# Key and query loads in half as many, longer transfers, and projection and routing steps woven in earlier

### What does this kernel compute?

```python
h = tok(x)                                              # embedding plus a low-rank term
h = h + sparse_attention(layernorm(h), ...)             # keys: the 307 most important tokens of a batch
h = h + moe_of_8(layernorm(h), ...)                     # top 2 of 8 experts, and a shared one
h = h + causal_latent_attention(layernorm(h), ...)      # all 1024 keys, causal
h = h + moe_of_32(layernorm(h), ...)                    # top 4 of 32 experts

att = einsum('bhqd,bhkd->bhqk', q, k) * SCALE           # the attention of either layer, in the main
att = softmax(where(mask, att, -inf))
y = einsum('bhqk,bhkd->bhqd', att, v) @ w_proj
```

### What does the change do?

Each unit's loads become six instead of twelve: one transfer fills 32 partitions (two products of parts, two parts next to each other in DRAM or one part read twice). The weights' columns are ordered on the host so that a row's four heads lie next to each other in DRAM, and layer 0's selected keys get a DRAM tensor of their own with 307 columns and lie densely in `ks`; a row of one partition is then 8 KB in one piece (2,456 bytes for layer 0's keys), where it was four pieces of 2 KB (614 bytes). The woven steps begin two key groups (six attention steps) ahead of the last unit instead of at its start, with four or five more attention steps ahead of the first `xtr` and, in layer 1, six more ahead of `xrank`.

```diff
-QPART = [0, 0, 1, 1, 0, 2]
-KPART = [0, 1, 0, 1, 2, 0]
+QPART = [(0, 1), (0, 0), (1, 2)]
+KPART = [(0, 1), (1, 2), (0, 0)]
...
-def weave(seq, at, gap, steps):
+def weave(seq, at, extra, steps):
     out = seq[:at]
-    for i, s in enumerate(steps):
-        out.append(s)
-        out += seq[at + i * gap:at + (i + 1) * gap]
-    return out + seq[at + len(steps) * gap:]
+    for s in steps:
+        n = extra.get(s, 0)
+        out += seq[at:at + n] + [s] + seq[at + n:at + n + 1]
+        at += n + 1
+    return out + seq[at:]
...
+        ks_of = [ks[:].rearrange("p a h t -> p a (h t)")[:, :, 0:G4 * TOPK].rearrange("p a (h t) -> p a h t", h=G4), ks[:]]
...
+        kd0 = nc.dram_tensor("k_parts_selected", [3, B, D, TOPK], BF16, kind="Internal").ap()
...
-        seq1 = weave(seq1, seq1.index(("scores", NU - 1, 0, 0)), 1, project_steps(0) + route_steps(0))
+        seq1 = weave(seq1, seq1.index(("scores", NU - 2, PLANS[1].ne - 2, 0)),
+                     {("xtr", 0, 0, 0): 5, ("xrank", 0): 6}, project_steps(0) + route_steps(0))
...
-        seq0 = weave(seq0, seq0.index(("scores", NU - 1, 0, 0)), 1, project_steps(0))
+        seq0 = weave(seq0, seq0.index(("scores", NU - 2, PLANS[0].ne - 2, 0)), {("xtr", 0, 0, 0): 4}, project_steps(0))
...
-            def load(layer, u, a):
...
-                        sp.dma_start(dst[16 * r:16 * r + 16, a, :, 0:w],
-                                     rows_[u, :, :, 0:w])\
-                          .then_inc(qk_in[layer][a], 16)
...
+            def load_two(layer, u, r, src, dst, parts_):
+
+                both = src.rearrange("s b (g r j) t -> s (b g) r (j t)", g=G4, j=G4)[:, u]
+                first, second = parts_
+                if first == second:
+                    both = both[first:first + 1].broadcast_to([2, HD, both.shape[2]])
+                else:
+                    both = both[first:second + 1]
+                sp.dma_start(dst[32 * r:32 * r + 32, u % 3, 0:both.shape[2]], both).then_inc(qk_in[layer][u % 3], 16)
+
+            def load(layer, u):
+
+                for r in range(3):
+                    load_two(layer, u, r, qd, qs[:].rearrange("p a h t -> p a (h t)"), QPART[r])
+                    load_two(layer, u, r, (kd0, kd)[layer], ks[:].rearrange("p a h t -> p a (h t)"), KPART[r])
...
-            for r in range(6):
-                load_group(0, r)
+            load(1, 0)
             store_pieces(NPC0 + 9, 7, q1, NPC0)
-            for r in range(6):
-                load_group(1, r)
+            load(1, 1)
...
+    def head_rows(w):
+        return w.reshape(w.shape[:-1] + (G4, G4, HD)).swapaxes(-1, -2).reshape(w.shape)
...
-        "wq": A(L0_attn_wq).T, "wk": A(L0_attn_wk).T, "wv": A(L0_attn_wv).T, "wo": A(L0_attn_wo).T,
+        "wq": head_rows(A(L0_attn_wq).T), "wk": head_rows(A(L0_attn_wk).T), "wv": A(L0_attn_wv).T, "wo": A(L0_attn_wo).T,
```

More of the change, by code:

```diff
@@ L535, in first_loads @@
                 sp.wait_ge(dve_left, 1)
-                load(0, 0, 0)
-                load(0, 1, 1)
+                load(0, 0)
+                load(0, 1)
             def clear_rows(i):
@@ L560, in attention_dma @@
                     sp.wait_ge(p_free[layer], steps.plan.ne * (v - 2) + 2)
-                    load(layer, v, v % 3)
+                    load(layer, v)
                     mrow(v - 1)
@@ L568, in q0 @@
                 b, i = divmod(i, 6)
-                return (qd, b, i // 2, (i % 2) * QW, QW) if i < 4 else (kd, b, i - 4, 0, TOPK)
+                return (qd, b, i // 2, (i % 2) * QW, QW) if i < 4 else (kd0, b, i - 4, 0, TOPK)
             store_pieces(0, NPC0 // B, q0, 0)
@@ L1640, in scores @@
                         hd = 2 * pair + j
-                        mm = pe.matmul(ps[0:n, 2 * pair + j, 0:w], ks[0:QROWS + 1, a, hd, c * chunk:c * chunk + n],
+                        mm = pe.matmul(ps[0:n, 2 * pair + j, 0:w], ks_of[layer][0:QROWS + 1, a, hd, c * chunk:c * chunk + n],
                                        qs[0:QROWS + 1, a, hd, qh * QW + q0:qh * QW + q0 + w],
@@ L1675, in max_scores @@
                     if i == 0:
-                        pe.wait_ge(qk_in[of][a], 192 * (v // 3) + 192)
+                        pe.wait_ge(qk_in[of][a], 96 * (v // 3) + 96)
                     bank = ring_bank(at)
@@ L1680, in max_scores @@
                         mm = pe.matmul(ps[:, bank, j * w:(j + 1) * w], qs[0:QROWS, a, hd + j, qt * P:(qt + 1) * P],
-                                       ks[0:QROWS, a, hd + j, k0:k0 + w], start=(j == 0),
+                                       ks_of[of][0:QROWS, a, hd + j, k0:k0 + w], start=(j == 0),
                                        stop=not diagonal, skip_group_check=True)
@@ L2035 @@
         "loraB": np.tile(np.pad(A(L0_tok_lora_B).T, ((32 - R, 0), (0, 0))), (TQ, 1)),
-        "wq": A(L0_attn_wq).T, "wk": A(L0_attn_wk).T, "wv": A(L0_attn_wv).T, "wo": A(L0_attn_wo).T,
+        "wq": head_rows(A(L0_attn_wq).T), "wk": head_rows(A(L0_attn_wk).T), "wv": A(L0_attn_wv).T, "wo": A(L0_attn_wo).T,
         "wi1": A(L0_attn_wi1).T, "wi2": A(L0_attn_wi2).T,
-        "bq": A(L0_attn_bq).reshape(KD, P).T, "bk": A(L0_attn_bk).reshape(KD, P).T,
+        "bq": head_rows(A(L0_attn_bq)).reshape(KD, P).T, "bk": head_rows(A(L0_attn_bk)).reshape(KD, P).T,
         "bv": A(L0_attn_bv), "bo": A(L0_attn_bo),
@@ L2047 @@
         "wq_lat": A(L1_attn_wq_lat), "wk_lat": A(L1_attn_wk_lat), "wv_lat": A(L1_attn_wv_lat),
-        "wq_heads": A(L1_attn_wq_heads), "wk_heads": A(L1_attn_wk_heads), "wv_heads": A(L1_attn_wv_heads),
+        "wq_heads": head_rows(A(L1_attn_wq_heads)), "wk_heads": head_rows(A(L1_attn_wk_heads)), "wv_heads": A(L1_attn_wv_heads),
         "w_proj": A(L1_attn_w_proj), "b_proj": A(L1_attn_b_proj),
```

### Where does the old version spend its time?

The page is one execution under the profiler, slowest core; times in us unless marked ns, Lnnn a source line. Parts: engine busy times, 40 slices in busy tenths (PEclk is TensorE's granted clock), DMA queues, the critical chain, the costliest instruction groups (busy, mean ns, idle before and its releaser), DMA issues.

```text
span 1014.7 us, 15887 instructions
## 1 busy us (share of the span) xinstructions
PE 824.3 (81%) x5248; PEld 483.8 (48%) x5248; DVE 666.4 (66%) x1615; ACT 505.2 (50%) x793; POOL 375.5 (37%) x437
## 2 busy tenths in 40 slices
PE   2779789999899777974699999999977499998800
PEld 1345233333476554632244444444534388988700
DVE  3895767777347778696988888888454533346523
ACT  2233166676644786351146666666654156665500
POOL 7677300000007545675122221222117773065065
PEclk9989689999979999997789999999979599999955
DMA  5106925232432343137647666685006799799553
GB/s 150 25 32 123 199 54 78 42 56 28 135 108 80 110 131 100 40 124 140 110 63 160 142 138 114 122 159 146 2 1 257 296 298 286 242 302 283 176 165 103
DMA packets 133216, 135.01 MB, mean 133 GB/s; under 512 B 13936, under 2 KB 116624, under 8 KB 131984
## 3 DMA queue, kind: packets, MB, share of 16 engines
q1 hardware_dynamic: 124032, 107.77, 42.5%
q0 software_dynamic: 9104, 26.23, 8.8%
HBM read 74.03 MB, written 65.82 MB: 138 GB/s over the span
## 4 chain that ended last, share of the span: by engine, by line
PE 53%; DVE 12%; POOL 12%; DMA 8%; issue 7%; ACT 4%; SPq 4%; DVEq 0%; POOLq 0%; ACTq 0%
PE ps L1658 10%; PE ps L1680 9%; PE ps L1641 8%; PE ps L1596 6%; PE ps L1607 5%; POOL sorted_x L814 4%; DMA ks<-k_parts 3%; POOL sorted_x L787 3%; POOL oN L870 3%; PE ps L1583 3%; SPq L517 2%; PE ps L1668 2%; PE ps L1714 2%; DVE mA L930 2%; PE ps L1685 1%
## 5 line engine op out<-in xcount | busy, mean ns | idle before, releaser
L1333 ACT ACTIVATE arena<-ps 128x1024 f32<-128x1024 f32 (+5 forms) x288 | 240.8, 881 | 162.3 <-PE ps L1641 161.0
L1680 PE MATMUL ps<-ks,arena 96*128 96x307 bf16 (+4 forms) x640 | 183.8, 337 | 28.8 <-DMA ks<-k_parts 19.3
L1641 PE MATMUL ps<-arena,ks 97*128 97x512 bf16 (+5 forms) x576 | 154.8, 354 | 5.1 <-DMA arena<-mT 4.9
L930 DVE TENSOR_REDUCE mA<-ps 128x1 f32<-128x512 f32 (+3 forms) x216 | 135.4, 666 | 29.1 <-PE ps L1685 20.2
L1658 PE MATMUL ps<-arena 128*32 128x512 f32 (+5 forms) x1152 | 135.0, 541 | 1.6 <-POOL arena L756 0.5
L1680 PEld LDWEIGHTS ps<-ks,arena 96*128 96x128 bf16 x640 | 57.6, 99 | 155.3 <-issue 48.0
L930 DVE TENSOR_REDUCE mbf<-ps 128x1 bf16<-128x307 f32 x256 | 103.5, 472 | 25.3 <-PE ps L1680 24.7
L1263 DVE COPY tail<-wbig 128x512 f32 x128 | 55.6, 435 | 82.4 <-issue 49.2
L870 POOL DMA_INDIRECT oN<-sorted_y,wk_sb x64 | 62.0, 969 | 95.8 <-DMA sorted_y<-tail 67.1
L754 POOL TENSOR_TENSOR post<-eps 128x1 f32<-128x1 f32 x64 | 12.4, 194 | 195.2 <-ACT arena L1333 195.2
L1596 PE MATMUL ps<-tail 128*128 128x128 f32 x512 | 69.7, 280 | 8.5 <-ACT tail L1532 5.0
(11 more groups left out here) (223 smaller groups left out, 1405.4 us busy)
## 6 DMA issues: line engine op xcount, KB each, us to landing
ks<-sorted_x SPq DMA_DIRECT2D x64, 256.0 KB, 3.9
sorted_y<-tail SPq DMA_DIRECT2D x64, 256.0 KB, 3.1
sorted_x<-wk_sb SPq DMA_DIRECT2D x10, 1280.0 KB, 9.1
arena<-q_parts SPq DMA_DIRECT2D x96, 128.0 KB, 5.3
wbig<-in_e_w SPq DMA_DIRECT2D x8, 1024.0 KB
q_parts<-arena SPq DMA_DIRECT2D x16, 384.0 KB, 3.0
ks<-k_parts SPq DMA_DIRECT2D x48, 128.0 KB, 7.6
sorted_x<-wk_sb SPq DMA_DIRECT2D x2, 1792.0 KB, 11.6
```

The costliest lines, as they stand in the source:

```text
L930: nc.vector.tensor_reduce(o, ps[:, bank, 0:per * w].rearrange("p (j k) -> p j k", j=per), AX.X, ALU.max).then_inc(free[bank], 1)
L1333: nc.scalar.activation(pT[0:n, g % 2, 2 * pair:2 * pair + 2, 0:w], ps[0:n, 2 * pair:2 * pair + 2, 0:w], ACT.Exp).then_inc(p_in[layer], 1)
L1641: mm = pe.matmul(ps[0:n, 2 * pair + j, 0:w], ks[0:QROWS + 1, a, hd, c * chunk:c * chunk + n], qs[0:QROWS + 1, a, hd, qh * QW + q0:qh * QW ...
L1680: mm = pe.matmul(ps[:, bank, j * w:(j + 1) * w], qs[0:QROWS, a, hd + j, qt * P:(qt + 1) * P], ks[0:QROWS, a, hd + j, k0:k0 + w], start=(j ...
```

### How long did it take before?

| what | before |
|---|---|
| median of three runs | 1023.63 us |
| profiled execution, its own time | 1016.43 us |
| its span, first to last instruction | 1014.7 us |
| mean granted TensorE clock | 0.916 of full speed |
| busy: TensorE (PE) / VectorE (DVE) / ScalarE (ACT) / GpSimd (POOL) | 81% / 66% / 50% / 37% |
| loads of query parts (`arena<-q_parts`) | 96 of 128.0 KB, median 5.3 us to landing |
| loads of key parts (`ks<-k_parts`), layer 1 | 48 of 128.0 KB, median 7.6 us |
| loads of key parts, layer 0 | 48 of 38.4 KB, median 4.7 us |

### What did the forecast say?

TensorE was taken to set the pace inside both attentions, leaving gains only at their edges: 11 us and 4 us at the starts, 5 and 3 at the ends, 23 in all, 1023.6 - 23 = 1000.6; predicted 1001 us, between 987 and 1014.

### Faster or slower?

Change in run time: +24.5%.

The changed kernel takes 1268.48 us (median of 4 runs, 1266.36 to 1271.54), the kernel before 1022.02 us beside it: a ratio of 1.245, 95% interval 1.2395 to 1.2505. The profiled execution took 1266.36 us (span 1264.6) at a mean granted clock of 0.827, against 0.916 before.

What follows compares the result with a forecast made beforehand.

Steps and rivals of the forecast that it cites:

- shorter loads at the starts of both attentions: Starts of both attentions, where TensorE stands: fewer issues and longer rows save 11 us in layer 1, 4 in layer 0.
- an earlier weave: Ends of both attentions: woven steps begun six steps earlier save 5 us in layer 1 and 3 us in layer 0.
- the term by which longer rows make a load shorter: Exposed load at layer 1's start: rows of 8 KB instead of 2 KB save a third of the transfer, 3 us.
- The third: Layer 1's exposed loads: the estimated share of a transfer saved by rows of 8 KB, 3 us.
- The way to "slower": Both attention starts: 192 long rows fill DMA engines worse than 768 short; loads take twice 10 us, about 1036 us; chance 0.04.
- The sentence that a faster load changes nothing inside the attentions: Inside both attentions TensorE sets the pace, busy 206.1 of 208.0 us, so faster later loads gain nothing.
- 6 forecast: Layer 1's first load: about 2.6 us saved by half the issues and 3 us by the transfer, 6 us counted.
- 4 forecast: Layer 0's attention start: twelve fewer issues release batch 1's held-back stores some 5 us earlier, of which 4 count.
- The second load's 5 us: Start of layer 1's attention: the second load, whose last transfer took 9.63 us, saves 5 us.
- the waits that the forecast named: Ends of both attentions: TensorE's longest waits, 4.6 us for normalized rows, 7.5 us for routing's hits, shortened by earlier woven steps.

### Why was the prediction wrong?

The forecast was 1001 us, some 2% faster, from shorter loads at the starts of both attentions (15 us) and an earlier weave (8 us). Measured were 1268.5 us, 24.5% slower.

**The main cause.** The new transfers list their source as 2 parts by 16 rows, with the 2 outermost, and so run on two of the 16 DMA engines: a load alone moved 53 GB/s at a DMA share of 0.13, and a load's last transfer took some 30 us where it had taken about 10. With the 16 rows put outermost, and rows, partitions, transfers and woven steps as in the change, the kernel took 1021.6 us instead of 1268.5, and a load's 1.57 MB moved in 7.9 us (200 GB/s), in a window with a DMA share of 0.97.

**The step that failed** is the term by which longer rows make a load shorter: rows of 8 KB instead of 2 KB were to save a third of a transfer, 3 us for an exposed load. It looked at the length of a row and at the number of issues, and took for granted that a transfer stays spread over the DMA engines as before. The new source's outermost dimension, 2, decided that, and the last transfer of a load went from 10 to 30 us. The direction followed from it. The third was a guess with no row behind it, and on 16 engines a good one: with the 16 rows outermost and the weave of before, the last transfer of layer 1's first load took 7.05 us instead of 10.37.

**The way to "slower" was named, but for another reason and priced for the wrong place.** The prediction said that long rows might fill the engines worse. The length of the rows was not the reason: with the 16 outermost, the same rows filled the engines to 0.97. The price was two exposed loads at twice their 10 us, for 1036 us; that is 1.2% above the time before, so even this sum lay within 2%, and none stood behind the chance of 0.04 for slower. A load's last transfer became three times as long, and, the larger part, it came out of hiding in every later unit. The sentence that a faster load changes nothing inside the attentions, where TensorE was busy for 206.1 of 208.0 us, is true of faster loads only. A unit of layer 1 took 29.8 us before (the chain passes the same VectorE step at 550.33, 580.14 and 609.95 us). In the changed kernel a later load is issued some 12 us after a unit's first maxima (712.05 after 699.68 us), when its buffer comes free, and 34 us of issues and transfers pass before the next unit's first maxima (745.92): the unit took 46.2 us. TensorE's waits for loads and for stores stuck behind them rose from 22 to 236 us.

**The clock added its part.** In 15 us in which TensorE stood for a load it was granted 0.50 of full speed, the lower of its two levels. Over most of layer 1's attention, standing between units, it had 0.84 on average where it had 0.98 before, and its busy time in the whole kernel rose by 42 us for the same work.

**The starts were worth about 9 us, not 15, once the engines were filled.** With the loads on 16 engines and the old weave the kernel gained 9.4 us (1010.25 against 1019.70). The first load of layer 1 landed 5.4 us sooner after its first issue (6 forecast): 2.1 us from the issues and 3.3 from the transfer. And layer 0's first scores came 4.2 us earlier (126.0 against 130.2 us; 4 forecast). The second load's 5 us did not come: TensorE's second wait there, 4.6 us long (18.2 in two waits, 13.6 the longest), stayed at 4.6 us. The load is no longer its cause: its last packet ended 6 us before TensorE went on (492.4 and 498.7 us). What is, the profile does not show.

**The woven steps were worth nothing, where 8 us were forecast.** Alone, with the loads as before, they gave 1020.56 us, a ratio of 1.0006 (0.9967 to 1.0045). TensorE's part of the end of layer 1's attention shows why. The last maxima, batch 0's first transposition of normalized rows and its ranks before, then the same two steps of batch 1 (start us, us, engine, line, operation, shapes; in brackets the wait ahead):

```profile
713.56 0.38 PE L1680 MATMUL ps<-ks,arena 96*128 96x512 bf16 x1
...
738.48 1.12 PE L1724 MATMUL ps<-ident,xn 128*128 128x128 f32 x4 [2.66 <-DVE xn L988]
...
755.94 0.39 PE L1750 MATMUL ps<-wo_sb,wk_sb 128*128 128x256 bf16 x1 [3.80 <-DVE wo_sb L1029]
...
784.81 3.67 PE L1724 MATMUL ps<-ident,xn 128*128 128x128 f32 x16 [4.63 <-DVE xn L988]
...
799.96 0.40 PE L1750 MATMUL ps<-wo_sb,wk_sb 128*128 128x256 bf16 x1 [7.53 <-DVE wo_sb L1029]
```

and batch 0's with the new weave and the loads on 16 engines:

```profile
719.42 0.38 PE L1682 MATMUL ps<-ks,arena 96*128 96x512 bf16 x1
...
743.88 1.06 PE L1726 MATMUL ps<-ident,xn 128*128 128x128 f32 x4
...
763.12 0.28 PE L1752 MATMUL ps<-wo_sb,wk_sb 128*128 128x256 bf16 x1
```

Batch 0's waits are gone, as forecast. But from the last maxima to the ranks TensorE takes 43.7 us, and with the same loads and the old weave it takes 43.9 (704.53 to 748.38 us): the added attention steps stand in the queue where the waits were. (In the kernel before it is 42.4.) And the waits that the forecast named, 4.6 us for normalized rows and 7.5 us for the routing's hits, were not batch 0's. They are batch 1's, behind the attention, which the weave does not touch, and they stand unchanged with it, 4.63 us at 788.80 and 7.53 us at 803.54. Batch 0's were 2.66 and 3.80 us in layer 1. The end hangs on the ranks, which let GpSimd's scatters and then the expert pairs begin. The attention steps moved ahead of them were no gain there: from 760 to 808 us, under the scatters, TensorE in the kernel before had been busy for only 27.6 of 48 us.

**Partly open:** why the new weave on top of the loads on 16 engines came out at 1021.6 us, 11 us above those loads alone, when the weave by itself costs nothing that the interval shows. A part goes with TensorE's clock. With the old weave, eight of twelve runs took 1006 to 1012 us at a mean granted clock of 0.908 to 0.925, and four took 1017 to 1019 us at 0.898 to 0.902. With the new weave, two of ten took 1013 to 1014 us at 0.908 and 0.909, and eight 1021 to 1026 us at 0.892 to 0.897. Like compared with like, the new weave is some 5 us slower; the rest of the 11 us is how often the clock was low. The old weave alone shows both clocks (below), so the low one is not the new weave's doing in every case; whether the new weave makes it more frequent is not shown, the two sets being from two chips.

### What carries over to other kernels?

When transfers are merged, look at the outermost dimension of the new source before counting bytes per row: here 2 parts outermost meant two engines, and 16 rows outermost all sixteen. The sign in the profile was a DMA share of 0.13, two sixteenths, while a load was all there was in flight. And price a slower transfer in every place where it is hidden, with the time it has there, not only where it is exposed now.

### What did the runs show of the hardware that was not expected?

A backlog on two engines holds back the issuing queue too. SyncE's issues in the kernel after, at the start of layer 0 (start us, us, then what; the last line is four stores):

```profile
89.90 0.64 SPq L523 DMA_DIRECT2D ks<-k_parts_selected  x1
...
96.20 4.27 SPq L523 DMA_DIRECT2D ks<-k_parts_selected  x1
...
112.82 15.30 SPq L512 DMA_DIRECT2D q_parts<-arena  x4
```

Issues of 0.6 us grow to as much as 4.9 us from the seventh transfer on, and four stores, 0.36 us each when nothing is queued, take 15.30 us. With the 16 rows outermost the same twelve issues take 0.59 to 0.63 us each. In the changed kernel ScalarE stands for the buffers of those stores, and TensorE stands 29.5 us for ScalarE, where it stood 2.8 us in the kernel before.

The granted clock at the start of layer 0's attention differs between profiles with the same work. The stretch in the kernel before, with the 16 rows outermost and the new weave, and with the 16 rows outermost and the old weave in two executions of the same kernel:

```profile
130.00:160.00 30.00, 29.36 (x172) 11.91 (x172) 22.13 (x56) 20.78 (x23) 0.51 (x1) 0.93 0.40 56
```

```profile
126.00:160.00 34.00, 33.99 (x135) 12.65 (x136) 18.25 (x44) 17.33 (x18) 0.51 (x1) 0.60 0.12 31
```

```profile
126.00:160.00 34.00, 34.00 (x138) 12.76 (x138) 18.27 (x44) 17.33 (x18) 0.51 (x1) 0.61 0.12 29
```

```profile
126.00:160.00 34.00, 33.59 (x194) 13.76 (x195) 24.82 (x63) 23.46 (x25) 0.51 (x1) 0.92 0.21 52
```

The last two are one kernel, on two chips; the runs on either chip alone spread as far (1003 to 1019 and 1006 to 1019 us). At 0.61 TensorE gets through 138 matmuls in the 34 us, at 0.92 through 194, with next to no idle time in either. From 140 to 150 us it is at 0.50, its lower level of 1.2 GHz, in the one and at 1.00 in the other; from 160 to 190 us both are at 1.00. The first load of layer 1 is then issued at 470.04 us in the one and at 457.44 in the other, and the two took 1018.67 and 1008.01 us. That is about 10 us of difference between executions that goes with the clock, as much as the loads on 16 engines are worth.
